# Where the decay factors of a state-space stage are subtracted, in what order its matmuls and loads stand, and when a residual product is taken

## The chip, the cores and the metric

The kernel runs on one core of a Trainium2 chip. The metric is the device time of one execution in microseconds (us). The core has a matmul engine (TensorE, PE in the rows; its weight loads are shown apart as PEld), a vector engine (VectorE, DVE), an activation engine (ScalarE, ACT), GpSimd (POOL) and a queue engine (SyncE, SP) that here only issues DMAs. Each engine works through its own program in order, and semaphores hold an instruction until work of another engine or a DMA is done.

## The reference, cut to what matters

The program has four phases: a convolution layer, a sort of graph edges, a state-space layer and a tail with experts. Only the third is touched. For a chunk of 128 tokens, with per-head step sizes `dt` and `dA = exp(dt * -exp(A_log))`, the reference runs this recurrence:

```
def step(state, inp):
    dA_t, dt_t, B_t, C_t, x_t = inp
    state = state * dA_t[:, :, None, None] + (dt_t[:, :, None] * x_t)[..., None] * B_t[:, None, None, :]
    y = jnp.einsum('bhpn,bn->bhp', state, C_t)
    return (state, y)
...
y = _rmsnorm(y * jax.nn.silu(z), gnorm_w, 1e-05)
return x + jnp.einsum('ble,de->bld', y, W_out)
```

The kernel computes it chunk by chunk. With `cum` the running sum of `log dA` in a chunk, head h's output at token t is a sum over earlier tokens s of `exp(min(cum[t] - cum[s], 0)) * (C[t].B[s]) * dt[s] x[s]`, plus `exp(cum[t]) * C[t]` times the state that was carried into the chunk.

## The kernel before, in words

The state-space phase (`phase_ssm`) goes over 32 tiles of 512 tokens, each of four chunks of 128, with eight heads. Work is laid out in slots `t`, one chunk per slot; each engine's program is a loop over slots in which `at(t, d)` gives the tile whose step d slots after its start falls in slot t, and `chunk(t, d)` the chunk. So an engine's order in a slot is the order of the code, and four slots make one tile. An image has two tiles; the first chunk of an image carries no state.

- SP, in a slot: `spread` broadcasts a chunk's `cum` (tile `CB`, 128 tokens by 8 heads by 128 tokens), then the stores of `cumT`, `t2F` and `ecumT` where they are due, then `spread_exp`, which broadcasts the exponentials of a chunk (tile `EB`, two DMAs).
- In every second slot, for two chunks: DVE's `decay_start` subtracts the per-token `cum` from heads 0 to 3 of `CB` and clamps at zero (L867), ACT's `turn_sign` does heads 4 to 7 as a Relu with the sign turned (L1250). Then ACT's `decay` takes the exponential of either half (L1256, L1258).
- DVE's `heads` and `carry` scale the values, `carry` multiplies `EB` by C (L893), and `decay_end` multiplies `CB` by the masked products of B and C (L899). One slot later PE's `attend` sums each pair of heads into `k_y` (L1121 with `CB`; where a state is carried, L1125 with `EB` and `carried`), and `renew` makes the new state (L1136). DVE's `skip` and `next_state` (L908 to L924) follow, and PE's next `attend` waits for the state.
- Once per tile, in the slot of step 3: ACT copies `dtab` out of PSUM (L1293), PE transposes it (L1180, L1182), DVE reads it in `step_sizes` (L940), and `residual` multiplies `xc` by `RB1` (L972) and adds it to `XT` (L974). Just ahead, DVE ends the tile's convolution (L850), for which ACT's last Silu (L1234) waits. In the slot of step 1, which is that of steps 5, 13 and 17 of other tiles too, PE sums squares (L1141) and ACT copies the sums to `raw` (L1274) between its Relus and its exponentials.

Of the kernel before, what the change touches and what calls it, by code (L numbers as in the profile page):

```python
# [8 lines left out]
ALU = mybir.AluOpType  # L9
# [7 lines left out]
P = 128  # L17
# [563 lines left out]
def phase_ssm(nc, D):  # L581
    with ExitStack() as ctx:
# [47 lines left out]
            "xn_in r_in x_done xcv_in cv_in halo_in silu_in z_done z_in dt_done hg_done dtab_in turned_done dv_in tab_in dabs_in dexp_in du_in "  # L630
            "dln_in dt_in cum_done cums_in ct_in ect_in se_in dts_in cum_out ecum_out sub_in turned_sub_in exp_in dec_in xs_turned gram_done bt_in xdt_in xw_in "
            "ce_in y_done snew_done h_in yd_in g_in sg_in out_done tt_in t2_in mean2_done xc2_in sq2_in x3_in x3_out went").split()}
# [125 lines left out]
        def _(sync):  # L758
# [32 lines left out]
            for t in range(SLOTS_SSM):  # L791
                if (n := chunk(t, 5)) is not None:
                    spread(n)
                if (k := at(t, 4)) is not None:
                    sync.wait_ge(S["ct_in"], k + 1)
                    sync.dma_start(D["cumT"][k].rearrange("c h t -> (c h) t"), cT[:, :]).then_inc(S["cum_out"], 16)
# [3 lines left out]
                if (k := at(t, 5)) is not None:  # L800
                    sync.wait_ge(S["ect_in"], k + 1)
                    sync.dma_start(D["ecumT"][k].rearrange("c h t -> (c h) t"), ecT[:, :]).then_inc(S["ecum_out"], 16)
                if (n := chunk(t, 6)) is not None:
                    spread_exp(n)
                if (k := at(t, 2)) is not None and 2 <= k + 1 < NS:
# [17 lines left out]
        def _(v):  # L823
# [19 lines left out]
            def conv(k, i):  # L843
# [10 lines left out]
                if k + 1 < NS:  # L854
# [3 lines left out]
                    else:  # L858
                        v.memset(XC[:, m, 0:KC - 1], 0.0).then_inc(S["halo_in"], 1)

            def decay_start(n):
                k, c = divmod(n, NC_)
                r = n % NCB
                v.wait_ge(cb_in[r], 16 * (n // NCB + 1))
                v.wait_ge(S["cums_in"], k + 1)
                for h in range(NH // 2):
                    ins = v.tensor_scalar(CB[r][:, h, :], CB[r][:, h, :], cumS[k % 2][:, c, h:h + 1], 0.0, ALU.subtract, ALU.min)  # L867
                ins.then_inc(S["sub_in"], 1)

# [97 lines left out]
            def scale(to, tile, by, signal):  # L967
                v.tensor_tensor(to[:, :, :], tile[:, :, :], by.unsqueeze(1).to_broadcast([P, CH, ST]), ALU.mult).then_inc(S[signal], 1)

            def residual(k):  # L970
                v.wait_ge(S["xn_in"], k + 1)
                own.did(v.tensor_tensor(xc[:, :, :], xc[:, :, :], RB1[:, 0, :].unsqueeze(1).to_broadcast([P, CH, ST]), ALU.mult))  # L972
                own.wait()
                v.tensor_tensor(XT[k % NXT][:, :, :], XT[k % NXT][:, :, :], xc[:, :, :], ALU.add).then_inc(S["r_in"], 1)  # L974

            for t in range(SLOTS_SSM + 1):
                if t - 1 in row_slots:
# [3 lines left out]
                    ins.then_inc(S["inv_in"], 1)  # L981
                if t % 2:
                    for x in range(2):
                        if (n := chunk(t + x, 7)) is not None:
                            decay_start(n)
                if (k := at(t, 0)) is not None:
# [25 lines left out]
                if (k := at(t, 5)) is not None:  # L1012
                    conv(k, 1)
                if (n := chunk(t, 7)) is not None:
                    decay_end(n)
# [45 lines left out]
        def _(pe):  # L1061
# [48 lines left out]
            def attend(n):  # L1110
                r = n % NCB
                pe.wait_ge(S["dec_in"], n + 1)
                if n >= 2:
                    pe.wait_ge(S["yd_in"], n - 1)
                last = not with_state(n)
                if with_state(n):
                    pe.wait_ge(S["ce_in"], n_with_state(n))
                    pe.wait_ge(S["h_in"], n_going_on(n - 1))
                for m in range(NX):
                    for j in range(2):  # L1120
                        mm = pe.matmul(k_y[n % 2][j * HD:(j + 1) * HD, m * P:(m + 1) * P], xdt[n % 2][:, 2 * m + j, :], CB[r][:, 2 * m + j, :], start=True, stop=last)  # L1121
                    if with_state(n):
                        for j in range(2):
                            half = slice(j * DS, (j + 1) * DS)
                            mm = pe.matmul(k_y[n % 2][half, m * P:(m + 1) * P], carried[half, m, :], EB[n % NEB][half, m, :], start=False, stop=True)  # L1125
                mm.then_inc(S["y_done"], 1)
# [77 lines left out]
        def _(act):  # L1204
# [39 lines left out]
            def turn_sign(n):  # L1244
# [3 lines left out]
                act.wait_ge(S["cums_in"], k + 1)  # L1248
                for h in range(NH // 2, NH):
                    ins = act.activation(CB[r][:, h, :], CB[r][:, h, :], ACT.Relu, bias=cumS[k % 2][:, c, h:h + 1], scale=-1.0)  # L1250
                ins.then_inc(S["turned_sub_in"], 1)

            def decay(n):
                low, high = CB[n % NCB][:, 0:NH // 2, :], CB[n % NCB][:, NH // 2:, :]
                act.wait_ge(S["turned_sub_in"], n + 1)
                act.activation(high, high, ACT.Exp, scale=-1.0)  # L1256
                act.wait_ge(S["sub_in"], n + 1)
                act.activation(low, low, ACT.Exp).then_inc(S["exp_in"], 1)  # L1258

# [1169 lines left out]
```

## Time and profile before

| what | value |
|---|---|
| median of 3 runs | 5659.98 us (5656.12 to 5667.79) |
| profiled execution, its own time | 5663.11 us |
| span of the profiled execution | 5661.3 us |
| busy over the span: PE, DVE, ACT, POOL | 5128.4, 3930.8, 2122.4, 1297.8 us |
| steady part of the state-space phase, 2100 to 3500 us: PE, DVE, ACT busy | 1395.39, 1357.71, 953.21 of 1400 us |

Busy shares over the whole span mix four phases. The state-space phase lies between about 1950 and 3570 us of the span, and the last row of the table is of its middle alone. Matmuls are pipelined and overlap, so PE's busy time does not show whether it waits; the starts of its instructions do.

### The profile page before, as it was taken

To read this page: it belongs to the slowest core of one execution; us is meant where nothing else is said; L and a number is where in the kernel's file an instruction comes from. 1 tells how busy PE (TensorE), PEld (TensorE's weight loads), DVE (VectorE), ACT (ScalarE), POOL (GpSimd) and SP (SyncE) were. 2 spreads that over 40 slices of the span, in tenths; PEclk is the share of its full clock that TensorE was granted. 3 is DMA by queue.
4 is the path that set the end of the run, shared out by engine and by line. 5 is a ranking of instruction groups with operands and counts; after the bars stand their busy time and mean duration, and the time that the engine had idled before them with its cause. 6 is when DMAs were issued, how large, how long until landed. Compare 5 with 4: busy or idle time off the path is not lost. (4 is left out here: it accounts for less than half of the span.)

```text
span 5661.3 us, 60718 instructions
## 1 busy us (share of the span) xinstructions
PE 5128.4 (91%) x20903; PEld 2356.8 (42%) x20903; DVE 3930.8 (69%) x7261; ACT 2122.4 (37%) x3395; POOL 1297.8 (23%) x1066
## 2 busy tenths in 40 slices
PE   6999999999215699999999999599999999999999
PEld 2333333333115344444444444245555554444443
DVE  3666666766689599999999999146666665044556
ACT  2333333332000366676666666133333332332111
POOL 0000000000000001111111111288888880710000
PEclk9999999999557799999999999799999999999999
DMA  4244243110200234433344433222222221217775
GB/s 188 97 160 175 101 167 145 71 45 19 43 0 4 74 91 114 120 117 109 112 113 120 117 112 99 76 55 52 51 55 61 52 52 53 60 51 228 222 223 182
DMA packets 361968, 564.49 MB, mean 100 GB/s; under 512 B 112432, under 2 KB 187156, under 8 KB 361016
## 3 DMA queue, kind: packets, MB, share of 16 engines
q1 hardware_dynamic: 249392, 290.50, 17.8%
q0 software_dynamic: 77696, 200.59, 10.8%
q10 hardware_dynamic: 34568, 69.49, 3.4%
q8 instruction: 165, 2.70, 0.2%
q14 instruction: 147, 1.20, 0.1%
HBM read 312.56 MB, written 247.66 MB: 99 GB/s over the span
## 5 line engine op out<-in xcount | busy, mean ns | idle before, releaser
L2184 PE MATMUL tail_k_h<-tail_X,tail_w 128*128 128x512 f32 x2048 | 915.2, 600 | 21.6 <-DMA tail_T<-t2F 14.8
L1853 POOL DMA_INDIRECT tail_G<-table,tail_src_i x512 | 815.5, 1593 | 187.0 <-issue 154.5
L2295 ACT ACTIVATE tail_H<-tail_k_h,tail_b 128x512 f32<-128x512 f32 x512 | 348.9, 687 | 891.9 <-PE tail_k_h L2184 891.5
L2195 PE MATMUL tail_k_o<-tail_H,tail_w 128*128 128x512 f32 x1472 | 646.7, 592 | 0.0
L1914 DVE TENSOR_TENSOR tail_hot<-tail_lanes,tail_digits 128x16384 bf16<-128x16384 bf16 x48 | 417.2, 8692 | 256.2 <-PE tail_k_counts L2172 240.0
L2184 PEld LDWEIGHTS tail_k_h<-tail_X,tail_w 128*128 128x128 f32 x2048 | 386.6, 192 | 497.3 <-issue 466.8
L404 PE MATMUL conv_pH<-conv_Y,conv_ffn 128*128 128x512 f32 x1024 | 501.8, 620 | 4.4 <-DVE conv_Y L322 2.2
L2195 PEld LDWEIGHTS tail_k_o<-tail_H,tail_w 128*128 128x128 f32 x1472 | 280.1, 190 | 351.6 <-issue 351.6
L552 ACT ACTIVATE conv_H<-conv_pH,conv_ffn_b 128x512 f32<-128x512 f32 x256 | 175.9, 687 | 464.8 <-PE conv_pH L404 464.8
L2286 ACT ACTIVATE tail_YS<-tail_k_o,tail_b_c 128x512 f32<-128x512 f32 x184 | 126.5, 687 | 505.3 <-PE tail_k_o L2195 505.3
L404 PEld LDWEIGHTS conv_pH<-conv_Y,conv_ffn 128*128 128x128 f32 x1024 | 180.7, 192 | 301.4 <-issue 217.7
L1079 PE MATMUL ssm_kp<-ssm_xn,ssm_w_x 128*128 128x512 f32 x640 | 301.5, 610 | 0.0
L850 DVE SCALAR_TENSOR_TENSOR ssm_XS<-ssm_XC,ssm_conv_w,ssm_XS 128x512 f32<-128x512 f32 x384 | 287.6, 749 | 9.1
L314 DVE TENSOR_REDUCE conv_nmax<-conv_pA 128x1 f32<-128x1024 f32 x128 | 150.8, 1220 | 176.5 <-PE conv_pA L429 176.5
L176 POOL DMA_DIRECT2D conv_X<-x x16 | 11.9, 742 | 1135.8 <-DMA t<-conv_X 1135.5
L729 POOL DMA_INDIRECT vstart<-ssm_VT,ssm_first x128 | 138.9, 1085 | 531.6 <-DVE ssm_VT L1027 484.2
L539 ACT ACTIVATE conv_PR<-conv_pA 128x1024 f32<-128x1024 f32 x128 | 128.8, 1021 | 350.5 <-PE conv_pA L443 350.5
L2208 PE MATMUL tail_k_o<-tail_H,tail_w 128*128 128x512 f32 x576 | 252.9, 592 | 0.0
L252 DVE TENSOR_TENSOR conv_K<-conv_K 128x512 f32<-128x512 f32 x352 | 242.1, 688 | 6.9
L253 DVE TENSOR_TENSOR conv_K<-conv_K 128x512 f32<-128x512 f32 x352 | 241.0, 685 | 0.0
L1085 PE MATMUL ssm_kp<-ssm_xn,ssm_w_z 128*128 128x512 f32 x512 | 238.2, 609 | 0.0
L415 PE MATMUL conv_pO<-conv_H,conv_ffn 128*128 128x512 f32 x512 | 235.7, 601 | 0.0
(390 smaller groups left out, 8631.6 us busy)
## 6 DMA issues: line engine op xcount, KB each, us to landing
running<-conv_nothing POOLq DMA_DIRECT2D x32, 3072.0 KB, 21.5
ssm_CB<-cumT SPq DMA_DIRECT2D x128, 512.0 KB, 5.2
early<-tail_YS ACTq DMA_DIRECT2D x92, 512.0 KB
tail_YE<-early SPq DMA_DIRECT2D x23, 2048.0 KB, 16.9
ssm_EB<-ecumT SPq DMA_DIRECT2D x224, 128.0 KB, 4.1
tail_ge<-gates SPq DMA_DIRECT2D x23, 1024.0 KB, 9.1
conv_X<-x POOLq DMA_DIRECT2D x16, 1024.0 KB
t<-conv_X SPq DMA_DIRECT2D x16, 1024.0 KB, 4.0
```

The lines of the kernel that those rows point to most:

```text
L252: v.tensor_tensor(o[:, :, 0:h], lo, hi[:, :, ::-1] if j == k else hi, ALU.min)
L253: ins = v.tensor_tensor(o[:, :, h:w], hi, lo[:, :, ::-1] if j == k else lo, ALU.max)
L404: mm = pe.matmul(pH[(f + 1) % 2][:, :], ffn1[:, h, f * P:(f + 1) * P], Y[b % 3][:, h, cols], start=(h == 0), stop=(h == CH - 1))
L850: ins = v.scalar_tensor_tensor(acc, XC[:, m, q:q + ST], conv_w[:, m, q:q + 1], acc, ALU.mult, ALU.add)
L1079: mm = pe.matmul(to[:, :], w_x[:, q, m * P:(m + 1) * P], xn[k % 2][:, q, :], start=(q == 0), stop=(q == CH - 1))
L1085: mm = pe.matmul(to[:, :], w_z[:, q, m * P:(m + 1) * P], xn[k % 2][:, q, :], start=(q == 0), stop=(q == CH - 1))
L1853: pool.indirect_dma_start(G[u][:, c, :], None, D["table"], bass.IndirectOffsetOnAxis(ap=src_i[u][:, c:c + 1], axis=0), bounds_check=M - 1, ...
L1914: v.tensor_tensor(hot[:, :, :, :], lanes[:, :, :].unsqueeze(1).to_broadcast([P, CW, P, 2]), digits[u][:, :, :].rearrange("p a (c w) -> p ( ...
L2184: mm = pe.matmul(k_h[m % 3][:, :], w1[:, x, k, f * P:(f + 1) * P], X[j % 2][:, k, :], start=(k == 0), stop=(k == CH - 1))
L2195: mm = pe.matmul(k_o[o][:, :], w2[:, x, f, o * P:(o + 1) * P], H[x % 2][:, f, :], start=(f == 0), stop=(f == FT - 1))
L2208: pe.matmul(k_o[o][:, :], w2[:, x, f, o * P:(o + 1) * P], H[x % 2][:, f, :], start=(x == 0 and f == 0), stop=False)
L2295: act.activation(H[x % 2][:, f, :], k_h[m % 3][:, :], ACT.Gelu, bias=b1[:, x, f:f + 1]).then_inc(M_["gelu_in"], 1)
```

## The change: what it does

- `decay_start` on DVE goes: its four subtractions a chunk are done by ACT's `turn_sign`, which now does eight Relus a chunk, and `decay` takes one exponential over all eight heads in the place of two over four.
- In `attend`, the eight sums with `CB` come first and then the eight with `EB`, where before two of either kind alternated; the accumulation in `k_y` is opened and closed once for all.
- On SP, `spread_exp` is issued ahead of the stores of `cumT`, `t2F` and `ecumT` of the same slot.
- `residual` is parted: its product (`residual_start`) stands ahead of `decay_end` in the slot, the addition where it was.

```
             for t in range(SLOTS_SSM):
                 if (n := chunk(t, 5)) is not None:
                     spread(n)
+                if (n := chunk(t, 6)) is not None:
+                    spread_exp(n)
...
-                if (n := chunk(t, 6)) is not None:
-                    spread_exp(n)
...
-            def decay_start(n):
-                k, c = divmod(n, NC_)
-                r = n % NCB
-                v.wait_ge(cb_in[r], 16 * (n // NCB + 1))
-                v.wait_ge(S["cums_in"], k + 1)
-                for h in range(NH // 2):
-                    ins = v.tensor_scalar(CB[r][:, h, :], CB[r][:, h, :], cumS[k % 2][:, c, h:h + 1], 0.0, ALU.subtract, ALU.min)
-                ins.then_inc(S["sub_in"], 1)
...
+            def residual_start(k):
+                v.wait_ge(S["xn_in"], k + 1)
+                v.tensor_tensor(xc[:, :, :], xc[:, :, :], RB1[:, 0, :].unsqueeze(1).to_broadcast([P, CH, ST]), ALU.mult).then_inc(S["xr_in"], 1)
+
             def residual(k):
-                v.wait_ge(S["xn_in"], k + 1)
-                own.did(v.tensor_tensor(xc[:, :, :], xc[:, :, :], RB1[:, 0, :].unsqueeze(1).to_broadcast([P, CH, ST]), ALU.mult))
-                own.wait()
+                v.wait_ge(S["xr_in"], k + 1)
                 v.tensor_tensor(XT[k % NXT][:, :, :], XT[k % NXT][:, :, :], xc[:, :, :], ALU.add).then_inc(S["r_in"], 1)
...
+                if (k := at(t, 3)) is not None:
+                    residual_start(k)
                 if (n := chunk(t, 7)) is not None:
                     decay_end(n)
...
                 for m in range(NX):
                     for j in range(2):
-                        mm = pe.matmul(k_y[n % 2][j * HD:(j + 1) * HD, m * P:(m + 1) * P], xdt[n % 2][:, 2 * m + j, :], CB[r][:, 2 * m + j, :], start=True, stop=last)
-                    if with_state(n):
+                        mm = pe.matmul(k_y[n % 2][j * HD:(j + 1) * HD, m * P:(m + 1) * P], xdt[n % 2][:, 2 * m + j, :], CB[r][:, 2 * m + j, :], start=(m == 0), stop=(last and m == NX - 1))
+                if with_state(n):
+                    for m in range(NX):
                         for j in range(2):
                             half = slice(j * DS, (j + 1) * DS)
-                            mm = pe.matmul(k_y[n % 2][half, m * P:(m + 1) * P], carried[half, m, :], EB[n % NEB][half, m, :], start=False, stop=True)
+                            mm = pe.matmul(k_y[n % 2][half, m * P:(m + 1) * P], carried[half, m, :], EB[n % NEB][half, m, :], start=False, stop=(m == NX - 1))
...
-                for h in range(NH // 2, NH):
+                for h in range(NH):
                     ins = act.activation(CB[r][:, h, :], CB[r][:, h, :], ACT.Relu, bias=cumS[k % 2][:, c, h:h + 1], scale=-1.0)
                 ins.then_inc(S["turned_sub_in"], 1)

             def decay(n):
-                low, high = CB[n % NCB][:, 0:NH // 2, :], CB[n % NCB][:, NH // 2:, :]
                 act.wait_ge(S["turned_sub_in"], n + 1)
-                act.activation(high, high, ACT.Exp, scale=-1.0)
-                act.wait_ge(S["sub_in"], n + 1)
-                act.activation(low, low, ACT.Exp).then_inc(S["exp_in"], 1)
+                act.activation(CB[n % NCB][:, :, :], CB[n % NCB][:, :, :], ACT.Exp, scale=-1.0).then_inc(S["exp_in"], 1)
```

On DVE, in the slot of step 3, from the output's addition (L1004) over `heads`, `decay_end` and `step_sizes` to the residual, the program of before has these rows (line numbers are those of each program's own file; in later fences `x4` means so many like instructions in a row):

```order
L1004 TENSOR_TENSOR ssm_XT2<-ssm_XT2,ssm_tt 128x1024
L874 TENSOR_TENSOR ssm_Mm0<-ssm_kp0,ssm_upper 128x128
L877 COPY ssm_BT0<-ssm_kp0 128x64
L881 TENSOR_TENSOR ssm_xdt0<-ssm_k_x,ssm_dt40 128x512
L884 TENSOR_TENSOR ssm_xw0<-ssm_k_x,ssm_dts0 128x512
L899 TENSOR_TENSOR ssm_CB0<-ssm_CB0,ssm_Mm0 128x1024
L940 TENSOR_TENSOR ssm_dv<-ssm_kp3,ssm_dt_b 128x32
L943 SCALAR_TENSOR_TENSOR ssm_de<-ssm_dv 128x32
L1026 COPY ssm_TAB1<-ssm_kp3 128x80
L1027 COPY ssm_VT1<-ssm_kp3 128x16
L972 TENSOR_TENSOR ssm_xc<-ssm_xc,ssm_RB1 128x1024
L974 TENSOR_TENSOR ssm_XT0<-ssm_XT0,ssm_xc 128x1024
```

In the changed program the same place on DVE reads:

```order
L993 TENSOR_TENSOR ssm_XT2<-ssm_XT2,ssm_tt 128x1024
L865 TENSOR_TENSOR ssm_Mm0<-ssm_kp0,ssm_upper 128x128
L868 COPY ssm_BT0<-ssm_kp0 128x64
L872 TENSOR_TENSOR ssm_xdt0<-ssm_k_x,ssm_dt40 128x512
L875 TENSOR_TENSOR ssm_xw0<-ssm_k_x,ssm_dts0 128x512
L963 TENSOR_TENSOR ssm_xc<-ssm_xc,ssm_RB1 128x1024
L890 TENSOR_TENSOR ssm_CB0<-ssm_CB0,ssm_Mm0 128x1024
L931 TENSOR_TENSOR ssm_dv<-ssm_kp3,ssm_dt_b 128x32
L934 SCALAR_TENSOR_TENSOR ssm_de<-ssm_dv 128x32
L1017 COPY ssm_TAB1<-ssm_kp3 128x80
L1018 COPY ssm_VT1<-ssm_kp3 128x16
L967 TENSOR_TENSOR ssm_XT0<-ssm_XT0,ssm_xc 128x1024
```

The residual's product (L972, now L963) has moved up over six rows and stands ahead of `decay_end` (L899, now L890); the eight subtractions (L867), which stood a few rows above this piece, are in the program no more.

On ACT, in the same slot, from the tile's last Silus to the copy of `dtab`, the program of before has:

```order
L1234 ACTIVATE ssm_XS0<-ssm_XS0 128x512 x2
L1250 ACTIVATE ssm_CB0<-ssm_CB0,ssm_cumS0 128x128 x4
L1250 ACTIVATE ssm_CB1<-ssm_CB1,ssm_cumS0 128x128 x4
L1256 ACT_TABLE_LOAD
L1256 ACTIVATE ssm_CB0<-ssm_CB0 128x512
L1258 ACTIVATE ssm_CB0<-ssm_CB0 128x512
L1256 ACTIVATE ssm_CB1<-ssm_CB1 128x512
L1258 ACTIVATE ssm_CB1<-ssm_CB1 128x512
L1293 ACTIVATE ssm_dtab<-ssm_kp1 64x512
```

The changed program has there:

```order
L1226 ACTIVATE ssm_XS0<-ssm_XS0 128x512 x2
L1242 ACTIVATE ssm_CB0<-ssm_CB0,ssm_cumS0 128x128 x8
L1242 ACTIVATE ssm_CB1<-ssm_CB1,ssm_cumS0 128x128 x8
L1247 ACT_TABLE_LOAD
L1247 ACTIVATE ssm_CB0<-ssm_CB0 128x1024
L1247 ACTIVATE ssm_CB1<-ssm_CB1 128x1024
L1282 ACTIVATE ssm_dtab<-ssm_kp1 64x512
```

Sixteen Relus and two exponentials stand ahead of the copy of `dtab` where eight Relus and four exponentials stood.

On PE, the same slot's `attend`, between the transposes of `dtab` and the new state, reads before:

```order
L1182 MATMUL ssm_kp2<-ssm_ident,ssm_dtab 128x64 x4
L1121 MATMUL ssm_k_y1<-ssm_CB3,ssm_xdt1 64x128 x2
L1125 MATMUL ssm_k_y1<-ssm_EB3,ssm_carried 64x128 x2
L1121 MATMUL ssm_k_y1<-ssm_CB3,ssm_xdt1 64x128 x2
L1125 MATMUL ssm_k_y1<-ssm_EB3,ssm_carried 64x128 x2
L1121 MATMUL ssm_k_y1<-ssm_CB3,ssm_xdt1 64x128 x2
L1125 MATMUL ssm_k_y1<-ssm_EB3,ssm_carried 64x128 x2
L1121 MATMUL ssm_k_y1<-ssm_CB3,ssm_xdt1 64x128 x2
L1125 MATMUL ssm_k_y1<-ssm_EB3,ssm_carried 64x128 x2
L1136 MATMUL ssm_k_s<-ssm_xw1,ssm_BT1 64x256 x2
```

In the changed program it reads:

```order
L1174 MATMUL ssm_kp2<-ssm_ident,ssm_dtab 128x64 x4
L1112 MATMUL ssm_k_y1<-ssm_CB3,ssm_xdt1 64x128 x8
L1117 MATMUL ssm_k_y1<-ssm_EB3,ssm_carried 64x128 x8
L1128 MATMUL ssm_k_s<-ssm_xw1,ssm_BT1 64x256 x2
```

Eight changes between the two kinds of sum, counting the one to the new state, have become two.

## Rows read from the trace of the kernel before

**Rows 1.** Busy time by engine, steady part of the phase: us, busy (x instructions), clock share, DMA share, GB/s.

```profile
2100.00:3500.00 1400.00, 1395.39 (x7135) 649.23 (x7134) 1357.71 (x3327) 953.21 (x1745) 196.70 (x250) 1.00 0.40 114
```

**Rows 2.** Waits of PE and DVE, 2100 to 3500 us: total, times, longest.

```profile
PE ssm_k_y L1121 <- DVE ssm_carried L924: 3.8, 7, 1.0
...
DVE ssm_dv L940 <- PE ssm_kp L1182: 6.9, 13, 0.6
```

**Rows 3.** Timeline of PE, `attend` with a state: start, length, line, form, count.

```profile
2702.48 0.44 PE L1121 MATMUL ssm_k_y<-ssm_CB,ssm_xdt 128*64 128x128 f32 x4
...
2705.42 0.65 PE L1136 MATMUL ssm_k_s<-ssm_xw,ssm_BT 128*64 128x256 f32 x4
```

**Rows 4.** Timeline of PE, `attend` of an image's first chunk, which has no state.

```profile
2663.34 1.09 PE L1121 MATMUL ssm_k_y<-ssm_CB,ssm_xdt 128*64 128x128 f32 x16
2664.26 0.60 PE L1136 MATMUL ssm_k_s<-ssm_xw,ssm_BT 128*64 128x256 f32 x4
```

**Rows 5.** Groups by line, 2100 to 3500 us: busy, mean ns of one | idle before.

```profile
L1250 ACT ACTIVATE ssm_CB<-ssm_CB,ssm_cumS 128x128 f32<-128x128 f32 x440 | 134.0, 391 | 0.0
...
L1241 ACT ACTIVATE ssm_SG<-ssm_G 128x1024 f32<-128x1024 f32 x56 | 56.2, 1061 | 0.0
```

**Rows 6.** Timeline of ACT, slot of step 3.

```profile
2693.75 0.63 ACT L1234 ACTIVATE ssm_XS<-ssm_XS 128x512 f32<-128x512 f32 x1 [2.10 <-DVE ssm_XS L850]
2694.29 2.43 ACT L1250 ACTIVATE ssm_CB<-ssm_CB,ssm_cumS 128x128 f32<-128x128 f32 x8
2696.73 1.28 ACT L1256 ACT_TABLE_LOAD   x1
2698.03 0.63 ACT L1256 ACTIVATE ssm_CB<-ssm_CB 128x512 f32<-128x512 f32 x1
...
2700.26 0.59 ACT L1293 ACTIVATE ssm_dtab<-ssm_kp 64x512 f32<-64x512 f32 x1
```

**Rows 7.** Timeline of DVE, the same slot.

```profile
2696.11 1.65 DVE L867 TENSOR_SCALAR ssm_CB<-ssm_CB,ssm_cumS 128x128 f32<-128x128 f32 x8
...
2702.26 1.22 DVE L899 TENSOR_TENSOR ssm_CB<-ssm_CB,ssm_Mm 128x1024 f32<-128x1024 f32 x1
2703.39 0.19 DVE L940 TENSOR_TENSOR ssm_dv<-ssm_kp,ssm_dt_b 128x32 f32<-128x32 f32 x1
...
2703.95 1.22 DVE L972 TENSOR_TENSOR ssm_xc<-ssm_xc,ssm_RB 128x1024 f32<-128x1024 f32 x1
2705.20 1.22 DVE L974 TENSOR_TENSOR ssm_XT<-ssm_XT,ssm_xc 128x1024 f32<-128x1024 f32 x1
```

**Rows 8.** Timeline of PE, transposes of `dtab` in this slot and five tiles earlier.

```profile
2701.88 0.28 PE L1180 MATMUL ssm_kp<-ssm_ident 128*128 128x1 f32 x2
...
2447.98 0.28 PE L1180 MATMUL ssm_kp<-ssm_ident 128*128 128x1 f32 x2
```

**Rows 9.** Timeline of DVE, where it waited for that earlier transpose.

```profile
2448.68 0.19 DVE L940 TENSOR_TENSOR ssm_dv<-ssm_kp,ssm_dt_b 128x32 f32<-128x32 f32 x1 [0.35 <-PE ssm_kp L1182]
```

**Rows 10.** Timeline of ACT, two slots later: copy to `raw`, last exponential of a chunk.

```profile
2723.53 0.59 ACT L1274 ACTIVATE ssm_raw<-ssm_kp 96x512 f32<-96x512 f32 x1 [3.45 <-PE ssm_kp L1141]
...
2726.98 0.62 ACT L1258 ACTIVATE ssm_CB<-ssm_CB 128x512 f32<-128x512 f32 x1
```

**Rows 11.** Timeline of DVE, that slot.

```profile
2725.35 0.68 DVE L893 TENSOR_TENSOR ssm_EB<-ssm_EB,ssm_C 128x512 f32<-128x512 f32 x1
...
2728.38 1.23 DVE L899 TENSOR_TENSOR ssm_CB<-ssm_CB,ssm_Mm 128x1024 f32<-128x1024 f32 x1
```

**Rows 12.** The tile before, the like slot: ACT's exponential, and DVE's product.

```profile
2673.95 0.61 ACT L1258 ACTIVATE ssm_CB<-ssm_CB 128x512 f32<-128x512 f32 x1
...
2677.01 1.22 DVE L899 TENSOR_TENSOR ssm_CB<-ssm_CB,ssm_Mm 128x1024 f32<-128x1024 f32 x1
```

**Rows 13.** Timeline of SP, behind the two stores, and the page's median time to landing.

```profile
2720.31 1.34 SPq L787 DMA_DIRECT2D ssm_EB<-ecumT  x2
...
ssm_EB<-ecumT SPq DMA_DIRECT2D x224, 128.0 KB, 4.1
```

More of the change, by code:

```diff
@@ L630, in phase_ssm @@
             "xn_in r_in x_done xcv_in cv_in halo_in silu_in z_done z_in dt_done hg_done dtab_in turned_done dv_in tab_in dabs_in dexp_in du_in "
-            "dln_in dt_in cum_done cums_in ct_in ect_in se_in dts_in cum_out ecum_out sub_in turned_sub_in exp_in dec_in xs_turned gram_done bt_in xdt_in xw_in "
+            "dln_in dt_in cum_done cums_in ct_in ect_in se_in dts_in cum_out ecum_out turned_sub_in xr_in exp_in dec_in xs_turned gram_done bt_in xdt_in xw_in "
             "ce_in y_done snew_done h_in yd_in g_in sg_in out_done tt_in t2_in mean2_done xc2_in sq2_in x3_in x3_out went").split()}
@@ L981, in _ @@
                     ins.then_inc(S["inv_in"], 1)
[L982 to L985, printed above, removed]
                 if (k := at(t, 0)) is not None:
```

## The prediction

> **What bounds the kernel now.** Busy time by engine over the steady part of the one phase that the change touches comes first [rows 1]: PE 1395.39, DVE 1357.71 and ACT 953.21 of 1400 us, at a granted clock of 1.00. So PE and DVE are both nearly full (99.7% and 97.0%), ACT is at 68%. PE's busy time overlaps, so the view of waits must say whether it stands still: PE's only named wait is 3.8 us in 7 places, DVE's longest total 6.9 us in 13 [rows 2]. Neither has air: what is taken from one alone is worth next to nothing, because the other is as long. The change takes from both, and gives to ACT. So three things are to be sized: what DVE loses, what PE loses, and whether ACT's longer runs come to stand in the way of either. The phase has 32 tiles of four slots; I work one tile through and multiply.
>
> **DVE loses the subtractions.** Eight take 1.65 us as a run and overlap their neighbour by 0.09, as L940 does L899, so 1.56 [rows 7]. There are two runs a tile: 3.12 us, 100 us in 32 tiles. The residual's product, one 128x1024 operation like L899 (1.22, 1.13 net of the overlap [rows 7]), is only moved.
>
> **PE loses changes of form.** A chunk with a state takes 2705.42 - 2702.48 = 2.94 us from its first sum to the new state [rows 3]. A chunk without one runs the eight sums with `CB` unbroken in 2664.26 - 2663.34 = 0.92 us [rows 4]. If the eight with `EB` cost as much, 1.84 us are work and 1.10 us lie in the eight changes between kinds, 0.14 each. Grouped, two changes remain: six saved, 0.83 us a chunk. Seven of eight chunks carry a state, 112 in all: 93 us. No row shows sums with `EB` unbroken; the bounds are no saving (they run at today's pace) and 0.92 + 0.92 + 0 = 1.10 us saved. I take 0.83, because both kinds have the same start-to-start times today.
>
> **A rule against this step.** The two sums of a pair lie on different rows of the array and write one PSUM bank; today the four passes of a pair, with its change of form, go by in 0.37 us for either kind (2.94 / 8) [rows 3]. The Trainium skill, "TensorEngine Tiling (Array Packing)", section "Restrictions and Gotchas", says that different row tiles cannot access the same PSUM bank at once. By that the sums with `EB` would go one after the other and grouping them would save nothing. The rows bear it out little, since the paired sums with `EB` take no longer than those with `CB`, whose tiles differ in columns alone. It is the third rival below.
>
> **ACT gains Relus.** A run of eight takes 2.43 us at 391 ns each [rows 5, 6], so starts lie (2.43 - 0.39) / 7 = 0.29 apart and eight more cost 2.33 us a run. One exponential over 1024 elements takes about what a Square over 1024 takes, 1.06 us [rows 5]; today a chunk's two take 0.63 + 0.62 less an overlap of 0.09, 1.16 [rows 6, 10]. So 0.10 us a chunk comes back. ACT stays below 80% of the stage. What counts is not its share but the two places where others wait behind it.
>
> **First place: the slot of step 3.** ACT cannot begin before DVE ends the tile's convolution (its Silu waits 2.10 us for it [rows 6]), so from there all is a race between ACT and DVE. ACT: the first exponential moves from 2698.03 to 2700.36 and ends at 2701.42; the second, overlapped by 0.09, at 2702.39; the copy of `dtab` then ends at about 2702.9, where today it ends at 2700.85 [rows 6]. PE's transpose, today at 2701.88 [rows 8], must now wait for it: 1.02 us later. DVE reads the transpose 2448.68 - 2447.98 = 0.70 us after it starts, as the place shows where DVE did wait for it [rows 8, 9]: at 2703.60. DVE itself would be there at 2703.39 - 1.56 + 1.13 = 2702.96 [rows 7], so it waits 0.64. At `decay_end` it does not wait: it comes at 2702.26 - 1.56 + 1.13 = 2701.83 [rows 7], 0.41 after the exponential. That is what the moved product is worth: without it DVE would stand 0.7 there and do the product after. The addition L974 now starts where L972 stood, 0.21 later: 2704.16 instead of 2705.20 [rows 7]. DVE has gained 1.04 of its 1.56 us.
>
> **Second place: two slots on.** The second run of subtractions goes too: DVE is 2.60 us earlier. PE, 1.02 late at the transpose, has passed two sets of grouped sums: 0.64 early. ACT was free at 2723.53 - 3.45 = 2720.08 and waited for PE [rows 10]; with 2.33 us of Relus more, behind a Square that follows PE (+0.19), it is free at 2722.60, still before PE's sums at 2722.89. The Relus are hidden there by 0.29 us; were that cover gone, each lost microsecond would fall on the exponential behind it. That exponential ends at 2726.98 + 0.62 - 0.64 - 0.10 = 2726.86 [rows 10]. DVE's `decay_end` comes at 2728.38 - 2.60 = 2725.78 [rows 11] and waits 1.08: 1.52 us remain. In the tile before, the exponential ended at 2674.56 and `decay_end` began at 2677.01 [rows 12], a slack of 2.45; there 2.60 - 0.74 = 1.86 of it go and DVE does not wait: 2.60 us remain. The two kinds of tile alternate (an image has two). Mean: 2.06 us a tile.
>
> **SP.** The pair of `EB` loads is issued at 2720.31, behind two stores that wait for DVE [rows 13], and read at 2725.35 [rows 11]. With DVE 2.60 earlier there and the stores 1.04 earlier, the read would come 3.48 us after the issue, and a load takes 4.1 us to land in the median [rows 13]: 0.6 us of waiting a tile. Ahead of the stores it waits for nothing of DVE's any more. I cost the move at nothing, its cover being the time in which the stores wait; without it up to 0.6 x 32 = 19 us would be lost. What is queued behind it, the stores and the next broadcast of `cum`, waits for later work of DVE and PE anyway.
>
> **Sum.** 2.06 x 32 = 66 us. The profiled execution took 5663.1 (its span 5661.3), so 5597; the runs' median lies 3.1 below it: **5594**. For the likeliest case a tile's gain may be off by half a microsecond either way, 16 us: 5578 to 5612.
>
> **Rivals.**
> - *Both engines keep all of it.* ACT's exponentials come in time everywhere, as they do in one kind of tile, and PE and DVE each shorten by their own work, 93 and 100 us. The lesser binds: about -95 with PE's small wait, 5565. For it: waits are few today. Against: the two waits above follow from rows.
> - *More waits than I see.* Two full engines and a third at nearly 80%, with covers of 0.41 and 0.29 us: one more microsecond lost a tile, 32 us, gives 5626. For it: those covers are thin. Against: the other meetings of DVE with PE and DMA cost at most 6.9 us in 1400 today [rows 2].
> - *The grouped sums save nothing* (the rule above). Then PE stays full and only its present wait of 3.8 us in 28 tiles [rows 2] can go: 5655, no change that can be told.
> - *Slower: ACT holds PE.* If the sums save less than the 1.02 us a tile that PE waits for `dtab`, spread over 3.5 chunks with a state, 0.29 us a chunk, PE, the fullest engine, ends later than today; with no saving at all by 1.02 x 32 = 33 us, 5693. Against: with PE that late DVE would have air, would end the convolution sooner and let ACT begin sooner. The Trainium skill, "ScalarE: Activation LUTs", section "Rules for kernel authors", sends Relu, minimum and addition to VectorE and not to ScalarE, which speaks for this rival. By the rows eight heads take 2.43 us on ACT against 1.65 on DVE [rows 6, 7], so the work does grow, but on the engine that has room.
>
> **How the numbers follow.** Chances: 0.60 for the forecast, 0.12 for all of it, 0.18 for more waits, 0.06 for no saving on PE, 0.04 for slower. A measurement of this kernel tells about 0.2%, 11 us, from no change: faster 0.90, same 0.06, slower 0.04. The range reaches to the two neighbouring cases, 5560 to 5628, which leaves out the last two and some of either edge.
>
> **What would show it.** In the changed trace: the grouped sums from first to new state in about 2.1 us; sixteen Relus in about 4.8 us; PE waiting a microsecond for ACT's copy of `dtab` and DVE 0.6 for PE at `step_sizes`; DVE waiting for the exponential in every other slot of step 1; PE no longer full, DVE's share about where it was. The forecast is wrong if the eight sums with `EB` take much over 1.1 us when grouped, if ACT loads a table between Relu and exponential more often than today, or if `EB` is waited for.

## The result, and the profile after

| kernel | median us | range, runs | ratio to before, 95% interval |
|---|---|---|---|
| before | 5659.79 | 5656.12 to 5667.79, 6 | 1 |
| changed | 5625.40 | 5618.63 to 5627.65, 6 | 0.9931 [0.992, 0.9943] |

The change is faster by 34 us. That lies inside the range of 5560 to 5628, near its upper end and above the 5578 to 5612 given for the likeliest case; 66 us were forecast. The profiled span went from 5661.3 to 5624.8 us. The page of the changed kernel has these busy times, then the view of busy time by engine over the middle of the phase this one row (columns as in [rows 1]):

```profile
PE 5052.8 (90%) x20903; PEld 2382.5 (42%) x20903; DVE 3829.4 (68%) x6749; ACT 2257.1 (40%) x3779; POOL 1286.0 (23%) x1066
```

```profile
2100.00:3450.00 1350.00, 1314.15 (x7054) 663.34 (x7055) 1255.19 (x2849) 1056.46 (x2057) 189.33 (x245) 0.99 0.41 117
```

DVE lost 101 us of work and ACT gained 135. PE is no longer full: 97.3% of the stretch where [rows 1] had 99.7%; DVE fell from 97.0 to 93.0%. So neither of the two is the bound any more; they wait. The view of waits of the same stretch, to be set beside [rows 2], says for what (total, times, longest):

```profile
PE ssm_kp L1172 <- ACT ssm_dtab L1282: 35.8, 27, 1.9
DVE ssm_CB L890 <- ACT ssm_CB L1247: 25.7, 28, 1.1
DVE ssm_dv L931 <- PE ssm_kp L1174: 16.9, 26, 1.0
```

Three waits come about once a tile: PE for ACT's copy of `dtab`, DVE for the transpose of that copy, and DVE for ACT's exponential. In some 27 tiles PE loses 35.8 us, DVE 42.6 in its two rows.

How long a tile takes is read from the starts of one instruction that comes once a tile, `step_sizes`. DVE's timeline has 28 tiles, 14 images, between these starts in the kernel before:

```profile
2044.00 0.19 DVE L940 TENSOR_TENSOR ssm_dv<-ssm_kp,ssm_dt_b 128x32 f32<-128x32 f32 x1 [0.53 <-PE ssm_kp L1182]
...
3463.66 0.19 DVE L940 TENSOR_TENSOR ssm_dv<-ssm_kp,ssm_dt_b 128x32 f32<-128x32 f32 x1 [0.57 <-PE ssm_kp L1182]
```

and these in the changed one, with four single tiles shown between:

```profile
2037.99 0.19 DVE L931 TENSOR_TENSOR ssm_dv<-ssm_kp,ssm_dt_b 128x32 f32<-128x32 f32 x1 [1.06 <-PE ssm_kp L1174]
...
2186.10 0.19 DVE L931 TENSOR_TENSOR ssm_dv<-ssm_kp,ssm_dt_b 128x32 f32<-128x32 f32 x1 [0.73 <-PE ssm_kp L1174]
...
2237.07 0.19 DVE L931 TENSOR_TENSOR ssm_dv<-ssm_kp,ssm_dt_b 128x32 f32<-128x32 f32 x1 [0.54 <-PE ssm_kp L1174]
...
2633.40 0.19 DVE L931 TENSOR_TENSOR ssm_dv<-ssm_kp,ssm_dt_b 128x32 f32<-128x32 f32 x1
...
2681.97 0.19 DVE L931 TENSOR_TENSOR ssm_dv<-ssm_kp,ssm_dt_b 128x32 f32<-128x32 f32 x1 [0.73 <-PE ssm_kp L1174]
...
2731.30 0.19 DVE L931 TENSOR_TENSOR ssm_dv<-ssm_kp,ssm_dt_b 128x32 f32<-128x32 f32 x1 [0.51 <-PE ssm_kp L1174]
...
3424.75 0.19 DVE L931 TENSOR_TENSOR ssm_dv<-ssm_kp,ssm_dt_b 128x32 f32<-128x32 f32 x1 [0.52 <-PE ssm_kp L1174]
```

An image went from 1419.66 / 14 = 101.40 us to 1386.76 / 14 = 99.05. Sixteen images at 2.35 make 37.6 us; the whole span lost 36.5. The forecast was 1.52 + 2.60 = 4.12 an image. The four starts in the middle show what became of the rest: 2633.40 to 2681.97 is 48.57 us and 2681.97 to 2731.30 is 49.33, an image of 97.90, which is 3.50 less than before; but 2186.10 to 2237.07, a tile of the second kind again, took 50.97. Nine of the fourteen tiles of that kind between the first and the last of these rows took 50.6 to 51.0, and one of the first kind 50.2.

What differs in a long tile, PE's timeline shows just behind the wait for `dtab` (the last row is that wait in a tile of the other kind):

```profile
2185.32 0.35 PE L1172 MATMUL ssm_kp<-ssm_ident 128*128 128x1 f32 x2 [1.83 <-ACT ssm_dtab L1282]
...
2185.99 1.96 PE L1112 MATMUL ssm_k_y<-ssm_CB,ssm_xdt 128*64 128x128 f32 x16
2187.89 1.84 PE L1117 MATMUL ssm_k_y<-ssm_EB,ssm_carried 64*64 64x128 f32 x16
2189.66 0.65 PE L1128 MATMUL ssm_k_s<-ssm_xw,ssm_BT 128*64 128x256 f32 x4
...
2681.19 0.35 PE L1172 MATMUL ssm_kp<-ssm_ident 128*128 128x1 f32 x2 [1.83 <-ACT ssm_dtab L1282]
...
2681.86 1.09 PE L1112 MATMUL ssm_k_y<-ssm_CB,ssm_xdt 128*64 128x128 f32 x16
2682.89 1.09 PE L1117 MATMUL ssm_k_y<-ssm_EB,ssm_carried 64*64 64x128 f32 x16
2683.91 0.65 PE L1128 MATMUL ssm_k_s<-ssm_xw,ssm_BT 128*64 128x256 f32 x4
...
2730.51 0.35 PE L1172 MATMUL ssm_kp<-ssm_ident 128*128 128x1 f32 x2 [0.83 <-ACT ssm_dtab L1282]
```

The same sums took 3.67 us from first to new state in one place and 2.05 in the other. The view by stretches gives the granted clock (the third number from the right) around either:

```profile
2184.00:2190.00 6.00, 4.68 (x42) 3.95 (x42) 4.51 (x13) 4.07 (x7) 2.06 (x2) 0.72 0.11 9
...
2680.00:2686.00 6.00, 4.81 (x46) 3.31 (x47) 5.10 (x16) 3.93 (x7) 2.14 (x2) 1.00 0.18 12
```

PE had stood still for 1.83 us both times. In one case the clock then stood at its lower level, 1.2 GHz, for about 0.28 x 6 / 0.5 = 3.4 us; in the other it stayed at 2.4 GHz. Over the 28 tiles PE waited for `dtab` 1.64 to 1.85 us 15 times, and the clock fell behind ten of these waits, those of the ten long tiles; behind the 13 waits of 0.83 to 0.88 us it never fell. What decides among the longer ones, these rows don't show.

### The profile page after: what moved, and what is told of

Same layout as the page of the kernel before. It is cut to its first block and busy times, and to the rows that moved or that the text cites. A ratio compares the mean times of both kernels' runs of the same rounds, so it can differ in the third digit from the quotient of the medians.

```text
span 5624.8 us, 60462 instructions
## 1 busy us (share of the span) xinstructions
PE 5052.8 (90%) x20903; PEld 2382.5 (42%) x20903; DVE 3829.4 (68%) x6749; ACT 2257.1 (40%) x3779; POOL 1286.0 (23%) x1066
## 5 line engine op out<-in xcount | busy, mean ns | idle before, releaser
L1842 POOL DMA_INDIRECT tail_G<-table,tail_src_i x512 | 831.9, 1625 | 185.8 <-issue 154.5
L1242 ACT ACTIVATE ssm_CB<-ssm_CB,ssm_cumS 128x128 f32<-128x128 f32 x1024 | 305.3, 389 | 0.0
L415 PE MATMUL conv_pH<-conv_H,conv_ffn 128*128 128x512 f32 x512 | 237.7, 608 | 0.0
```

The costliest lines, as they stand in the source:

```text
L1842: pool.indirect_dma_start(G[u][:, c, :], None, D["table"], bass.IndirectOffsetOnAxis(ap=src_i[u][:, c:c + 1], axis=0), bounds_check=M - 1, ...
```

## The experiments

The theory: the change works through PE and DVE as forecast, and what is missing is lost at ACT's longer block of two chunks ahead of `dtab`, directly by waits and indirectly by the clock that falls behind PE's wait. The rivals: the missing part is lost elsewhere (the moved product, the loads), or one of the parts gives less than it was priced at. All kernels are the changed one with the edit shown, but for group_only, which starts from before, and for the three that start from split_tab (split_both, split_res, split_loads). The kernel before, run beside them, had medians of 5661.3 to 5664.31.

| kernel | edit | median us | ratio to before [95%] |
|---|---|---|---|
| dtab_first | `dtab` copied between the exponentials | 5578.83 | 0.9851 [0.9838, 0.9865] |
| split_tab | the second chunk's Relus behind it too | 5558.91 | 0.9816 [0.9803, 0.983] |
| filler | a matmul in PE's wait | 5606.79 | 0.9896 [0.9881, 0.9911] |
| no_group | sums alternate as before | 5661.73 | 0.9997 [0.9988, 1.0006] |
| group_only | before, only the sums grouped | 5645.56 | 0.9973 [0.9963, 0.9983] |
| residual_back | product back beside the addition | 5625.85 | 0.9938 [0.9924, 0.9952] |
| loads_back | `EB` loads back behind the stores | 5633.04 | 0.9947 [0.9933, 0.996] |
| split_both | one chunk at a time in every slot | 5580.66 | 0.9863 [0.9847, 0.988] |
| split_res | split_tab and residual_back | 5557.19 | 0.9816 [0.9803, 0.9829] |
| split_loads | split_tab and loads_back | 5601.64 | 0.9897 [0.9882, 0.9912] |

**ACT's order, one step: dtab_first.** On ACT the copy of `dtab` is taken between the exponentials of the two chunks.

```diff
                 if t % 2:
-                    for x in range(2):
-                        if (n := chunk(t + x, 7)) is not None:
-                            decay(n)
+                    if (n := chunk(t, 7)) is not None:
+                        decay(n)
                 if t in tab_slots:
                     ...
                     act.activation(dtab[lo:hi, :], BANK["tab", b][lo:hi, :], ACT.Copy).then_inc(S["dtab_in"], 1)
+                if t % 2 and (n := chunk(t + 1, 7)) is not None:
+                    decay(n)
```

> The changed kernel, with ACT's copy of dtab moved between the two exponentials of the slot of step 3 (the second is not needed before the next slot). Theory 1: half of the missing gain is PE's standstill for dtab (35.8 us of waits in 27 tiles) together with the fall of the granted clock to 0.5 for 3.4 us that follows it in 10 of the 15 images, each lengthening its tile from 49.3 to 50.9 us. The copy ends about 0.9 us sooner, so PE waits under 0.5 us a tile, the clock stays at 1.0 through the phase, DVE no longer waits at step_sizes (0.65 us a tile): 16 us for the clock and up to 20 for DVE, 5590 to 5605. Theory 2: the clock's fall lies in PE's slack and costs nothing, only DVE's wait counts: 5605 to 5612 at most.

Measured: 5578.83, 47 us less than the change and below both theories' ranges. The view of waits, 2100 to 3400 us:

```profile
DVE ssm_CB L890 <- ACT ssm_CB L1247: 19.9, 28, 0.9
...
PE ssm_kp L1172 <- ACT ssm_dtab L1280: 11.7, 13, 0.9
```

A copy of 0.6 us that comes one exponential sooner takes PE's wait from 35.8 to 11.7 us, and DVE's wait for the transpose leaves the list. More is gained than the microsecond a tile by which the copy moved. The clock stands at 1.00 over this stretch, and the tiles take 47.4 and 48.6 us in turn, an image 96.0: against the 97.90 of the change's images in which the clock held, some 30 of the 47 us are waits, and the rest is what the falls of the clock cost.

**ACT's order, both steps: split_tab.** In the slot of step 3 the second chunk's Relus go behind the copy too.

```diff
-                    for x in range(2):
+                    for x in range(2 if t in row_slots else 1):
                         if (n := chunk(t + x, 7)) is not None:
                             turn_sign(n)
...
                 if t % 2 and (n := chunk(t + 1, 7)) is not None:
+                    if t not in row_slots:
+                        turn_sign(n)
                     decay(n)
```

> The changed kernel, where in the slot of step 3 ACT does one chunk at a time: eight Relus, exponential, copy of dtab, then eight Relus and the exponential of the second chunk. The copy ends at about 7.1 us after the convolution, bound by PE's own product as before the change, and PE's transpose starts 8.05 after it, as before. Theory 1: no wait of PE, no fall of the clock, DVE arrives after the transpose: 5580 to 5598. Theory 2: 5603 to 5612.

Measured: 5558.91, 101 us under before and again below both ranges. DVE's longest wait and what is left of that for the exponential, 2100 to 3400 us, and the busy times:

```profile
DVE ssm_du L937 <- ACT ssm_de L1288: 10.4, 14, 0.8
...
DVE ssm_CB L890 <- ACT ssm_CB L1247: 0.6, 1, 0.6
```

```profile
2100.00:3400.00 1300.00, 1297.88 (x7059) 655.95 (x7060) 1253.99 (x2856) 1055.54 (x2051) 191.71 (x249) 1.00 0.43 122
```

The waits for the copy and for the transpose are no longer in the view, that for the exponential is 0.6 us; PE is full again (99.8%) at a clock of 1.00, and every tile takes 47.4 to 47.6 us. This is what the parts of the change are worth when ACT stands in nobody's way: the rival *both engines keep all of it*, 5565. ACT has as much work as in the change; only its order differs. That order was not tried in the kernel before; no wait of PE or DVE for ACT is named there in the stretch of [rows 2].

**The clock by itself: filler.** PE gets one matmul ahead of its wait for `dtab`; its result is overwritten by the transposes. It gives no one anything and can only keep PE busy.

```diff
+                    pe.matmul(to[:, :], ident[:, :], w_x[:, 0, 0:ST], start=True, stop=True)
                     pe.wait_ge(S["dtab_in"], b + 1)
```

> The changed kernel with one more matmul of 128x512 on PE (0.86 us of passes, its result is overwritten) just ahead of its wait for dtab. ACT's copy is as late as in the changed kernel, so the transpose starts at the same place, but PE stands still 0.9 us less. Theory 1: the granted clock no longer falls, the tiles with the state in both halves all take 49.3 us: 10 x 1.6 = 16 us less, about 5609. Theory 2: the same as the changed kernel, 5625, or a little above.

Measured: 5606.79, 19 us less than the change, with more work in it, as the first theory had it. Waits and busy times, 2100 to 3400 us:

```profile
DVE ssm_CB L890 <- ACT ssm_CB L1248: 23.4, 27, 1.0
DVE ssm_dv L931 <- PE ssm_kp L1175: 14.2, 25, 0.7
...
PE ssm_kp L1173 <- ACT ssm_dtab L1283: 11.6, 13, 0.9
```

```profile
2100.00:3400.00 1300.00, 1288.41 (x6938) 645.63 (x6937) 1222.86 (x2783) 1028.01 (x1997) 186.51 (x239) 1.00 0.42 118
```

DVE's two waits for ACT and the transpose are nearly those of the change; but the clock stays at 1.00, none of PE's grouped sums is stretched, and the tiles take 48.5 and 49.3 in turn, an image 97.8. The difference of 1.3 an image is the price of the clock, 20 us in sixteen.

**The sums alone: no_group and group_only.** In one `attend` is put back as before; in the other it is the only part that is changed.

```diff
                 for m in range(NX):
                     for j in range(2):
-                        ... CB ..., start=(m == 0), stop=(last and m == NX - 1))
-                if with_state(n):
-                    for m in range(NX):
+                        ... CB ..., start=True, stop=last)
+                    if with_state(n):
                         for j in range(2):
                             ...
```

> The changed kernel with the pairs of sums alternating on PE as before the change (2.94 us a chunk for 2.05). If PE's saving is what lets the rest be worth something, PE is full again and its wait for dtab is added: 5650 to 5675. If DVE's and ACT's waits set the time by themselves and PE has air, 5625 to 5635.

> The kernel before with one part of the change alone: PE's sums grouped (0.9 us less a chunk). Theory: before the change PE and DVE are equally long, so taking from PE alone is worth only the little that DVE waits today (11 us in 1400, 13 in the phase): 5645 to 5660. Rival: PE alone bounds, DVE's full look is waiting: 5560 to 5590.

Measured: 5661.73 and 5645.56. Without grouping, 1300 us of the phase have:

```profile
2100.00:3400.00 1300.00, 1299.42 (x6631) 602.37 (x6630) 1180.26 (x2687) 994.49 (x1924) 179.83 (x232) 1.00 0.41 115
```

```profile
DVE ssm_tt L926 <- PE ssm_kp L1083: 49.9, 25, 2.5
DVE ssm_CB L890 <- ACT ssm_CB L1246: 24.2, 26, 1.0
```

PE is full (99.95%), and what DVE was spared became waiting for PE: no change. The time is in the first theory's range, but PE's wait for `dtab`, which it counted on, is not there: PE has no named wait in this stretch. With the sums alone it is the other way about:

```profile
PE ssm_k_y L1121 <- DVE ssm_carried L924: 52.4, 26, 2.8
```

```profile
2100.00:3400.00 1300.00, 1241.49 (x6629) 627.81 (x6628) 1263.07 (x3098) 882.28 (x1622) 183.03 (x232) 0.99 0.41 115
```

PE waits for DVE's state, and of the 93 us forecast for PE about 15 reach the end (0.27%), at the edge of the first theory's range. The clock falls here too (0.97 in nine of the 26 stretches of 50 us), so not all that is missing is DVE's. Neither part is worth much alone; together they gave 34, and 101 with ACT's order.

**The moved product: residual_back and split_res.** `residual_start(k)` is called directly ahead of `residual(k)` again, in the change and in split_tab.

```diff
-                if (k := at(t, 3)) is not None:
-                    residual_start(k)
...
+                    residual_start(k)
                     residual(k)
```

> The changed kernel with the residual's product back beside its addition. By the prediction DVE then comes to the decay's product 1.13 us sooner, waits 0.7 us there for the exponential, still waits for the transpose of dtab, and does the product after it: 1.13 us a tile later from there on, 36 us: 5650 to 5662. Rival: the place is made good by DVE's next wait, for the exponential two slots on (0.95 us a tile in the changed kernel): 5625 to 5635.

> The kernel split_tab with the residual's product back beside its addition. In split_tab PE is full and DVE, whose work has the same length either way, waits 16 us in 1300: if only the sum of DVE's work counts, the same as split_tab, 5553 to 5566. Rival: with the exponential due 2.3 us sooner nothing waits for it, and the product ahead only delays the decay's product, so taking it back is worth a few us, below 5553.

Measured: 5625.85 beside the change's 5625.40, where the prediction would have had 5650 to 5662, and 5557.19 beside split_tab's 5558.91: nothing either way. DVE's timeline of residual_back shows the slot of step 3 and, ahead of it, the slot of step 1:

```profile
2657.67 1.22 DVE L890 TENSOR_TENSOR ssm_CB<-ssm_CB,ssm_Mm 128x1024 f32<-128x1024 f32 x1
...
2682.12 1.23 DVE L890 TENSOR_TENSOR ssm_CB<-ssm_CB,ssm_Mm 128x1024 f32<-128x1024 f32 x1 [0.69 <-ACT ssm_CB L1246]
2684.44 0.19 DVE L931 TENSOR_TENSOR ssm_dv<-ssm_kp,ssm_dt_b 128x32 f32<-128x32 f32 x1 [1.09 <-PE ssm_kp L1173]
```

In the slot of step 3 DVE now stands 0.69 us for the exponential and 1.09 for the transpose, and does the product after both. But in the slot of step 1 of this kind of tile the wait that the change has there (0.99 at 2655.21, shown below) is gone in return: DVE comes later to an exponential that is no sooner. Over 2100 to 3400 us its waits at L890 and L931 are 22.2 + 29.1 us here against 24.6 + 16.4 in the change, 10.3 more; those at L899 and L985, where the change waits 5.7 + 4.2 for PE's output, are 0.2 here. The sums are even, but in the changed kernel that is in part luck of the clock: its waits at L899 and L985 come nine times each, in the nine long tiles. In residual_back an image in which the clock holds takes 98.4 to 98.7 us against 97.9 to 98.1 in the change, so the product put back costs about half a microsecond an image, 8 us in sixteen; but the clock fell in six of 14 images there and in ten of 14 in the change. In split_tab, whose clock does not fall, the product's place is worth nothing. The 36 us that the prediction implies came in neither.

**The loads: loads_back and split_loads.** `spread_exp` stands behind the three stores again, in the change and in split_tab.

```diff
-                if (n := chunk(t, 6)) is not None:
-                    spread_exp(n)
                 ... (the stores)
+                if (n := chunk(t, 6)) is not None:
+                    spread_exp(n)
```

> The changed kernel with the loads of the spread exponentials back behind the stores on SP. By the prediction DVE's product that reads them waits about 0.6 us in one slot of each tile. Two slots' work later DVE waits for the exponential anyway (0.95 us a tile), so if the load's wait is taken out of that one, the same as the changed kernel: 5620 to 5632. Rival: it comes on top: 5640 to 5646.

> The kernel split_tab with the loads of the spread exponentials back behind the stores on SP. In the changed kernel with the same edit DVE waited 33.6 us in 1300 for those loads, but lost only about 7 us, because it waited less for the exponential behind them. In split_tab nothing waits for that exponential, so the wait should count: 1.3 us a tile against a DVE with 16 us of waits in 1300 to give, 5575 to 5600. Rival: PE, full by now, is not held by it, 5553 to 5566.

Measured: 5633.04, ratio 0.9947 against the change's 0.9931, with intervals that overlap, a microsecond above the first range; and 5601.64, 43 us over split_tab, at the upper end of what was expected. DVE's wait for the load is the same in both (loads_back first, then split_loads with PE's wait beside it):

```profile
DVE ssm_EB L884 <- DMA ssm_EB<-ecumT: 33.6, 26, 2.7
...
DVE ssm_CB L890 <- ACT ssm_CB L1247: 1.2, 4, 0.4
```

```profile
PE ssm_k_y L1112 <- DVE ssm_carried L915: 33.2, 27, 2.6
DVE ssm_EB L884 <- DMA ssm_EB<-ecumT: 31.7, 27, 2.3
```

1.2 to 1.3 us a tile are waited for the load. In loads_back that falls into the time that DVE would have waited for the exponential right behind it, whose 24.6 us in the same stretch of the change shrink to 1.2; in split_tab there is no such wait, and PE stands for the state instead.

**One chunk at a time everywhere: split_both.** The slots in which ACT copies `raw` are treated as split_tab treats the others.

```diff
-                    for x in range(2 if t in row_slots else 1):
-                        if (n := chunk(t + x, 7)) is not None:
-                            turn_sign(n)
+                    if (n := chunk(t, 7)) is not None:
+                        turn_sign(n)
...
-                    if t not in row_slots:
-                        turn_sign(n)
+                    turn_sign(n)
                     decay(n)
```

> The kernel split_tab, with one chunk at a time on ACT in the slots of step 1 too: the copy of the row sums to raw comes after eight Relus, not sixteen. If the Relus ahead of that copy still cost something, DVE's wait for the exponential there goes: 5545 to 5558. If PE is full by now (its waits in split_tab are 1.4 us in 1300), the same as split_tab, 5555 to 5562; and if ACT's taps, which come 2.4 us later in that slot, hold PE's products, slower than split_tab.

Measured: 5580.66, 22 us over split_tab, the third case that was named. In those slots the second chunk's block now stands ahead of ACT's later work, and others wait for that work (2100 to 3400 us):

```profile
DVE ssm_inv L973 <- ACT ssm_inv L1317: 32.8, 27, 1.6
PEld ssm_kp L1076 <- ACT ssm_XS L1213: 31.7, 27, 1.4
```

So here splitting paid where somebody waited behind the first block, and cost where somebody waited behind the second.

## Why the prediction was half right

**What bounds the kernel, and that both engines must be relieved:** right, and shown by no_group (0.9997) and group_only (0.9973).

**DVE's and PE's savings:** right. DVE's busy time fell by 101.4 us (100 forecast). The grouped sums take 2.05 us (2.12 forecast), and those with `EB` 1.02 like those with `CB`. The Trainium skill, "TensorEngine Tiling (Array Packing)", section "Restrictions and Gotchas", has it that different row tiles cannot access one PSUM bank at once. The unbroken sums with `EB`, on two row tiles, show no price for that here; whether two of their passes were ever under way together, the rows don't say. The third rival falls. One sign was off: DVE's share was to stay about where it was and fell from 97.0 to 93.0%, since its waits grew.

**First place:** right to a tenth for ACT and DVE, but not for PE's wait. ACT's timeline in the slot that answers to [rows 6]:

```profile
2671.94 0.63 ACT L1226 ACTIVATE ssm_XS<-ssm_XS 128x512 f32<-128x512 f32 x1 [2.98 <-DVE ssm_XS L850]
2672.48 4.77 ACT L1242 ACTIVATE ssm_CB<-ssm_CB,ssm_cumS 128x128 f32<-128x128 f32 x16
...
2678.56 2.00 ACT L1247 ACTIVATE ssm_CB<-ssm_CB 128x1024 f32<-128x1024 f32 x2
2680.47 0.57 ACT L1282 ACTIVATE ssm_dtab<-ssm_kp 64x512 f32<-64x512 f32 x1
```

Sixteen Relus take 4.77 us (4.76), and from the Silu's start to the end of the copy it is 9.10 (2702.9 - 2693.75 = 9.15 forecast). DVE waited 0.73 at `step_sizes` (0.64). The 0.7 that DVE would stand at `decay_end` without the moved product came too (0.69 in residual_back), but DVE's later waits take up most of what is lost. PE was to wait "a microsecond" for the copy; in this tile it waited 1.83. The forecast's 1.02 is how much later the transpose starts than before, and that came true: 9.25 us behind the Silu's start (2681.19 - 2671.94) where it was 8.13 (2701.88 - 2693.75), 1.12 more. But PE, with its shorter sums, was ready 0.71 sooner than before, and its wait is both together. It was behind these longer waits that the clock fell.

**Second place:** here the sum went wrong. For the kind of tile of [rows 10, 11] a wait of 1.08 was forecast and 0.84 came (DVE's row of 2705.00). For the other kind, [rows 12], the prediction said "there 2.60 - 0.74 = 1.86 of it go and DVE does not wait". DVE did wait, 0.99 us (the row of 2655.21):

```profile
2655.21 1.23 DVE L890 TENSOR_TENSOR ssm_CB<-ssm_CB,ssm_Mm 128x1024 f32<-128x1024 f32 x1 [0.99 <-ACT ssm_CB L1247]
...
2705.00 1.23 DVE L890 TENSOR_TENSOR ssm_CB<-ssm_CB,ssm_Mm 128x1024 f32<-128x1024 f32 x1 [0.84 <-ACT ssm_CB L1247]
```

The 0.74 holds two sets of grouped sums, but in that tile one of the two chunks is the first of its image, has only sums with `CB`, and gains nothing by grouping [rows 4]: PE is 0.83 later there than assumed. And the Relus are not hidden there: their cover of 0.29 was worked out in the kind of [rows 10] alone, where ACT had 3.45 us of waiting for PE before the copy to `raw` and keeps 0.53 of it. In the kind of [rows 12] it had 1.64, less than the 2.33 us of Relus that were added. ACT's timeline of this kind, before (first row) and after, with the copy in the kind of [rows 10] last:

```profile
2670.63 0.59 ACT L1274 ACTIVATE ssm_raw<-ssm_kp 96x512 f32<-96x512 f32 x1 [1.64 <-PE ssm_kp L1141]
...
2646.67 4.77 ACT L1242 ACTIVATE ssm_CB<-ssm_CB,ssm_cumS 128x128 f32<-128x128 f32 x16
2651.34 0.58 ACT L1263 ACTIVATE ssm_raw<-ssm_kp 96x512 f32<-96x512 f32 x1
...
2701.12 0.59 ACT L1263 ACTIVATE ssm_raw<-ssm_kp 96x512 f32<-96x512 f32 x1 [0.53 <-PE ssm_kp L1133]
```

In the changed kernel the copy to `raw` follows the Relus there without a gap. So an image in which the clock held gained 3.50 and not 4.12: 0.62 x 16 = 10 us of the missing 32.

**What the sum did not hold at all:** the clock. PE's wait of about a microsecond was forecast and priced as a delay alone. Images in which the clock held take 97.90; the mean is 99.05, so 1.15 x 16 = 18 us went to the tiles in which the clock fell, and filler gives 19 back. With the 10 above that is 28 of the 32 us between forecast and median; the other 4 are not placed, and lie within the range of the runs. The total came out where the rival *more waits than I see* had put it, 5626, but by coincidence: some two thirds of what could be placed is time at the lower clock, not the further waits that this rival meant. The range held because it was drawn out to that rival.

**SP:** the move was costed at nothing, and at up to 19 us with its cover gone. Undone, it cost 8 us in the change, within the intervals, and 43 us in split_tab. The wait forecast at 0.6 a tile was 1.2 to 1.3; why it is twice as long is not placed.

**Slower rival:** that ACT holds PE was true (35.8 us of wait), and the grouped sums paid for it. Where they save nothing, in no_group, the time is 5661.73 and not this rival's 5693, and PE has no wait for the copy. The Trainium skill, "ScalarE: Activation LUTs", section "Rules for kernel authors", sends Relu to VectorE. For a run of eight the rows agree (2.43 us on ACT against 1.65 on DVE). But with the sums grouped, the move to ACT together with the loads and the product gives 20 us (group_only to the change); in split_tab's order it gives 87, and 44 where the loads stand as before (split_loads). No run has the move alone. Which engine has room counted for more here than which is faster.

## What to carry to other kernels

When two engines are full, relieve both and then look at what the engine that takes the work over does next: its order there, above all the place of a 0.6 us copy, and not its load, cost two thirds of the gain (34 of 101 us were left). Work out each place for every kind of tile: a cover of 3.45 us in one kind was 1.64 in the other. Price a short standstill of PE by what its next instructions take as well as by its length, and look for tiles of one kind that differ only there. A part that shows nothing when undone in a kernel that waits elsewhere (the loads, 8 us) can be worth several times that once the wait is gone (43 us), so undo parts in the best version too.

## What the runs showed of the hardware that had not been expected

After a wait of 1.83 us PE's clock was at times at 1.2 GHz for about 3.4 us, and the tile 1.6 us longer (50.97 against 49.33); after a wait as long, in another tile, it stayed at 2.4. One matmul in the wait was enough that no sum was stretched in 28 tiles of filler. In dtab_first, whose waits of PE were 0.9 us at most, the clock stood at 1.00 over the whole stretch as well. The length of the wait alone does not decide: in split_loads PE waited 1.36 to 2.61 us for DVE's state in 13 places between 2100 and 3400 us, and the clock stood at 1.00 in every stretch of 50 us there. What sets the one or the other is open.
